# Both heads of a local-attention pair in one score stage, maxima subtracted by a matmul, late expert weights staged by GpSimd

**Trace summary.** One profiled execution on the slowest core, in us unless ns is written; L12 is line 12 of the kernel. 1 busy time (PEld: TensorE's weight loads), 2 busy tenths in 40 slices (PEclk: granted clock), 3 DMA queues, 4 the chain that ended last, 5 costly groups with the idle time before them and its releaser, 6 DMA issues.

```text
span 913.9 us, 13606 instructions; the slowest of 8 cores (902.4 to 913.9 us)
## 1 busy us (share of the span) xinstructions
PE 725.9 (79%) x5102; PEld 500.1 (55%) x5102; DVE 586.4 (64%) x1443; ACT 397.8 (44%) x891; POOL 205.9 (23%) x224
## 2 busy tenths in 40 slices
PE   5000278998996779999998989789878996889998
PEld 4000265666565555656676546555555484457777
DVE  4999957664758887378546556664754467655553
ACT  1300024665665435456544454245334522644442
POOL 3454546323500415053100000000000120011111
PEclk9555599998999969699999999989998998999999
DMA  7950000000000000000010000110011011000000
GB/s 188 315 174 0 0 1 1 1 1 1 1 1 1 1 1 1 0 1 1 2 36 21 17 2 2 36 36 2 2 41 32 2 32 36 6 1 1 1 1 12
DMA packets 18770, 23.10 MB, mean 25 GB/s; under 512 B 4496, under 2 KB 15504, under 8 KB 18448
## 3 DMA queue, kind: packets, MB, share of 16 engines
q1 hardware_dynamic: 18704, 22.23, 8.3%
HBM read 15.47 MB, written 0.26 MB: 17 GB/s over the span
## 4 chain that ended last, share of the span: by engine, by line
PE 50%; DVE 32%; ACT 6%; SPq 4%; issue 4%; DMA 2%; POOL 2%; DVEq 1%; POOLq 0%; ACTq 0%
PE psum L483 9%; PE psum L1307 5%; DVE maxima L1165 5%; SPq L963 4%; PE psum L510 3%; PE psum L1379 2%; PE psum L491 2%; PE psum L1093 2%; DVE arena L686 2%; DVE arena L681 2%; PE psum L1068 2%; PE psum L1277 2%; DMA qk<-arena 2%; PE psum L1311 2%; PE psum L1341 2%
## 5 line engine op out<-in xcount | busy, mean ns | idle before, releaser
L483 PE MATMUL psum<-L0a_wqkv,ident 128*128 128x192 f32 x848 | 182.9, 357 | 5.7 <-DMA L0a_wqkv<-in_L0a_wqkv 5.7
L437 POOL TENSOR_TENSOR rstd<-mv,minus_half 128x2 f32<-128x2 f32 (+3 forms) x58 | 57.2, 993 | 526.8 <-DVE mv L415 398.8
L483 PEld LDWEIGHTS psum<-L0a_wqkv,ident 128*128 128x128 f32 x848 | 150.1, 207 | 27.7 <-issue 26.4
L1165 DVE TENSOR_REDUCE maxima<-psum 128x4 f32<-128x1024 f32 (+1 forms) x64 | 71.8, 1150 | 46.4 <-PE psum L1043 46.2
L491 PE MATMUL psum<-ident,tok 128*128 128x128 f32 x52 | 12.2, 322 | 96.9 <-DVE tok L664 88.6
L934 ACT ACTIVATE arena<-psum 128x512 f32<-128x512 f32 (+1 forms) x128 | 69.2, 570 | 45.4 <-PE psum L1093 45.1
L491 PEld LDWEIGHTS psum<-ident,tok 128*128 128x128 f32 x52 | 6.8, 160 | 103.3 <-DVE tok L664 87.8
L1450 ACT ACTIVATE arena<-psum,maxima 128x128 f32<-128x128 f32 (+1 forms) x128 | 49.2, 391 | 31.0 <-DVE maxima L1518 30.5
L1307 PE MATMUL psum<-arena 64*128 64x128 f32 (+1 forms) x256 | 57.0, 347 | 3.0 <-ACT arena L1436 3.0
L1478 POOL TENSOR_TENSOR arena<-arena,minus_half 128x8 f32<-128x8 f32 x32 | 54.8, 1712 | 2.7
L1307 PEld LDWEIGHTS psum<-arena 64*128 64x128 f32 x256 | 36.4, 203 | 20.5 <-issue 9.6
(11 more groups left out here) (423 smaller groups left out, 1641.3 us busy)
## 6 DMA issues: line engine op xcount, KB each, us to landing
qk<-arena SPq DMA_DIRECT2D x96, 64.0 KB
L1f_w<-in_L1f_w SPq DMA_DIRECT2D x2, 2048.0 KB, 14.8
L0f_wqkv<-in_L0f_wqkv SPq DMA_DIRECT2D x2, 768.0 KB, 8.0
L3b_dec<-in_L3b_dec SPq DMA_DIRECT2D x1, 768.0 KB, 8.4
L0f_w<-in_L0f_w SPq DMA_DIRECT2D x2, 341.0 KB, 7.7
L0a_w<-in_L0a_w SPq DMA_DIRECT2D x2, 256.0 KB, 6.3
L0f_wo<-in_L0f_wo SPq DMA_DIRECT2D x2, 256.0 KB, 7.5
L2f_w<-in_L2f_w SPq DMA_DIRECT2D x2, 256.0 KB, 8.6
```

Source lines behind the costliest of these rows:

```text
L437: pool.tensor_tensor(rstd[s][:, 0:n], mv[s][:, 0:n, 1], minus_half[:, 0:n], ALU.pow)\
L483: pe.matmul(bank(s, quiet[s], 192, 320), w["ident"][:], w["L0a_wqkv"][:, 0:192], start=True, stop=True, skip_group_check=True)
L1165: dve.tensor_reduce(maxima[s][:, at:at + 4].rearrange("p (i h) -> p h i", h=2), psum[s][:, first * BANK:(first + 2) * BANK].rearrange("p ( ...
```

**Old kernel.**

| what | value |
|---|---|
| median of 3 runs | 915.63 us |
| profiled execution | 915.67 us, its span 913.9 us (core 1) |
| spans of the cores | 902.4 to 913.9 us |
| PE busy | 725.9 us (79%), of it fillers (L483) 182.9 us |
| DVE busy | 586.4 us (64%) |
| ACT busy | 397.8 us (44%) |
| POOL busy | 205.9 us (23%) |
| chain that ended last | PE 50%, DVE 32%, ACT 6%, SPq 4%, issue 4%, DMA 2%, POOL 2% |

**Task.**

```python
# local attention: window 64, 8 heads of 64, float32
sim = einsum('bhwid,bhwjd->bhwij', bq * 8.0, [window before, own window] of k)
sim = where((i < j) | (i > j + 64) | (j == -1), -max, sim)
out = einsum('bhwij,bhwjd->bhwid', softmax(sim), [window before, own window] of v)
# full attention: 16 heads of 8
out = softmax(q @ k.T * scale) @ v
```

**Change tried.**

- Local attention: `scores` is one stage per pair. The matmuls of the two heads alternate, and so do the row halves of the array; the four mask matmuls go in two turns, of which each has both row halves and both column halves (diagonal). It waits for the exponentials of both heads of the pair before; it raises `s_ready` once per head, at the head's last mask. `turn_probs` transposes three full 128x128 blocks per head instead of two full ones and one of 64 rows, into 768 columns instead of 640; `weigh` reads them at other offsets.
- Full attention: the parts lie on other partitions of `qk` (partition 8h + c for product c), so one transfer places both halves: 6 of 128 KB per slot and attention, 48 in all. Transfers 2 and 4 go ahead of 1 and 5, and VectorE's two copies for them ahead of its two subtractions. `chunk` uses 64 rows instead of 48. The transfers of the maxima are gone: `unit` has one more matmul, of `sel3` with the turned maxima (two in the causal attention), which adds the negated maxima. The waits of chunks 2 to 7 are a stage of their own (`clear`).
- Experts: GpSimd stages the late weights of both matrices, 14 copies per slot and layer, with one load of registers.
- TURNS and WARM are new throughout. The entries of WARM are 424 before and 475 after.

```diff
-        LOC_TENSOR = loc_order("S0a S0b S1a S1b T0 S2a W0 S2b T1 S3a W1 S3b T2 O0 W2 T3 O1 W3 O2 O3")
+        LOC_TENSOR = loc_order("S0 S1 T0 W0 S2 T1 W1 S3 T2 O0 W2 T3 O1 W3 O2 O3")
...
                 if pair > 0:
-                    pe.wait_ge(*sig("probs_made", s).next(pe))
+                    pe.wait_ge(*sig("probs_made", s).next(pe, 2))
...
                 for o, q0, k0, n in ((0, 0, 0, P), (P, P, 64, LOOK)):
-                    pe.matmul(d[:, o:o + n], qT[r, at + q0:at + q0 + P], kT[r, at + k0:at + k0 + n], start=o == 0, stop=False,
-                              skip_group_check=True)
-                for half in range(2):
-                    r, rows_, unit_ = quarter(hh, half)
-                    last = pe.matmul(d[rows_, 0:P + LOOK], unit_, w["band_qk"][r, half], start=False, stop=True,
-                                     skip_group_check=True)
-                last.then_inc(*sig("s_ready", s).up())
+                    for hh in range(2):
+                        r = slice(64 * hh, 64 * hh + 64)
+                        pe.matmul(bank(s, hh, n, o), qT[r, at + q0:at + q0 + P], kT[r, at + k0:at + k0 + n], start=o == 0, stop=False,
+                                  skip_group_check=True)
+                for turn in range(2):
+                    for hh in range(2):
+                        r, rows_, unit_ = quarter(hh, (hh + turn) % 2)
+                        last = pe.matmul(bank(s, hh)[rows_, 0:P + LOOK], unit_, w["band_qk"][r, (hh + turn) % 2], start=False,
+                                         stop=True, skip_group_check=True)
+                        if turn == 1:
+                            last.then_inc(*sig("s_ready", s).up())
...
-                    o = psum[s][:, 2 * BANK + hh * (LOOK + P):2 * BANK + (hh + 1) * (LOOK + P)]
-                    pe.transpose(o[:, 0:P], pr[:, hh, 0:P], w["ident"][:])
-                    pe.transpose(o[:, P:LOOK], pr[0:64, hh, P:2 * P], w["ident"][0:64, 0:64])
-                    last = pe.transpose(o[:, LOOK:LOOK + P], pr[:, hh, 2 * P:3 * P], w["ident"][:])
+                    o = psum[s][:, 2 * BANK + hh * PROB:2 * BANK + (hh + 1) * PROB]
+                    for at, block in ((0, 2), (P, 0), (2 * P, 1)):
+                        last = pe.transpose(o[:, at:at + P], pr[:, hh, block * P:(block + 1) * P], w["ident"][:])
...
-            for hh in range(2):
-                r = 64 * hh
-                placed = sig("placed", s)
-                placed.raised += 16
-                sp.dma_start(qk[s][part_rows(r, c)].rearrange("p i side n -> p i (side n)"),
-                             part_row(parts, c)[r:r + 64, :]).then_inc(placed.sem, 16)
+            placed = sig("placed", s)
+            placed.raised += 16
+            sp.dma_start(qk[s][c:c + 121:8].rearrange("p i side n -> p i (side n)"),
+                         part_row(att_split(s)[2], c)).then_inc(placed.sem, 16)
...
-                if pair % 4 == 0 and hh == 0:
-                    pe.wait_ge(*sig(f"max_placed{pair // 4}", s).next(pe, 32))
...
+                tops = att_rows(s, pair // 4)[r]
+                if a.causal:
+                    for kt in range(TT):
+                        pe.matmul(bank(s, hh, SEQ - kt * P, kt * SEQ), max_row(hh, pair), tops[:, kt * P:SEQ], start=False, stop=False,
+                                  skip_group_check=True)
+                else:
+                    pe.matmul(bank(s, hh).rearrange("p (kt q) -> p kt q", kt=TT), max_row(hh, pair),
+                              tops.unsqueeze(1).to_broadcast([64, TT, SEQ]), start=True, stop=False, skip_group_check=True)
...
+                    stage_late(pool, s, layer, g, "up_used", lambda b, at: pool.tensor_copy(late_up[b], w1[:, bass.ds(at, BANK)]))\
+                        .then_inc(*sig("late_up", s).up())
...
+                    stage_late(pool, s, layer, g, "down_used", lambda b, at: pool.tensor_copy(late_down[b], w2[:, bass.ds(at, BANK)]))\
+                        .then_inc(*sig("late_down", s).up())
```

More of the change, by code:

```diff
@@ L64 @@
 PAIRS = len(PARTS_Q)
-PARTS = 8 * PAIRS
 class Signal:
@@ L1093, in unit @@
                     last = pe.matmul(bank(s, hh, SEQ - q0, kt * SEQ), ks[r, pair, kt * P:(kt + 1) * P], qs[r, pair, q0:SEQ],
-                                     start=not a.causal and kt == 0, stop=kt == 1, skip_group_check=True)
+                                     start=False, stop=kt == 1, skip_group_check=True)
                 last.then_inc(*sig("st_ready", s).up())
@@ L1109, in att_tensor @@
             for step, stage, n in ATT_STEPS:
+                if stage == "chunk" and n >= 2:
+                    for s in (yield step):
+                        clear(s, n)
                 for s in (yield step):
@@ L1362, in loc_tensor @@
                     if stage == "scores":
-                        scores(s, pair, hh)
+                        scores(s, pair)
                     elif stage == "turn":
```

151 lines of the change are left out of this document (67 added, 84 removed), and 25 rows, old and new, of the table WARM.

**After the run.** Run time went down by 3.5%.

The changed kernel takes 882.7 us (median, 879.9 to 884.1) where the kernel before, on the same chip, takes 915.6: a ratio of 0.9645 (95% interval 0.9606 to 0.9685), 33 us less. The forecast was 887.

What follows compares the result with a forecast made beforehand. PE with some slack was taken to bound the local stretch, latencies the full attentions and experts. 915.7 - 20 (local) - 13 (placing) + 8 (maxima) - 4 (experts) = 886.7, so 887 us; likeliest case 872 to 902, overall range 864 to 913.

Steps and rivals of the forecast that it cites:

- the likeliest case: Whole kernel: the forecast of 887 us, with its own range of 872 to 902 and a chance of 0.48.
- the local stretch: Local attention and L0b, 125 to 465 us: 340 us become about 320, 20 us saved.
- the rest: Outside the local stretch: placing -13, maxima +8, experts -4 us, together -9.
- Score stage and turns: Local attention: 1.07 us per score pair, 0.75 us per turn of the probabilities; 29 and 16 us of PE's time saved.
- the ledger: Local stretch: real work 219 us, fillers 70 (71 more fillers cost 23), empty time 31 as before; 320 us in all.
- Rival A: Local stretch: a slot's own chain becomes the bound, giving 5 us instead of 20; 902 us, chance 0.20.
- Placing: Full attention, q and k transfers: six issues of 0.6 us; 20 to 32 us spared, half of the middle credited, 13.
- an issue of 0.43 us: Placing q and k: 16 partitions use all 16 engines, issues fall to about 0.43 us; some 2 us more, not summed.
- Maxima by a matmul: Full attention units: one more matmul in each of 128 units costs 8 us; bounds 3 and 26.
- Experts: Late weights staged by POOL at 1.04 us a copy: 4 us credited; from 4 lost to 12 gained.
- Rival C: Local stretch: with thinner PE work the granted clock falls to 0.75, deciding from about 0.79; 924 us, chance 0.13.
- estimate of 15 us of waits: Experts: POOL's copies and DVE copies hold each other up, one meeting in four; little on the chain, credit unchanged.

Runs made afterwards that it cites:

- e3: The changed kernel with the four score passes of one head ahead of the other head's four, masks still behind both: 883.7 and 883.8 us.
- e8: The changed kernel with the score stage in two blocks, each head's masks right behind its own passes: 900.1 us, 0.9819 of the kernel before.
- e1: The kernel before with only the joint score stage for both heads, in the old orders and fillers: 941.9 us, 1.0273 of the kernel before.
- e2: The kernel before with the joint score stage and six full transposes, in the old orders and fillers: 930.0 us, 1.0153 of the kernel before.
- e6: The kernel before with the joint score stage, old orders, and three fillers in each empty turn of the second head: 938.4 us, 1.0240.
- e9: The changed kernel with each q and k transfer split into two row halves, 12 issues per slot attention instead of 6: 933.4 us, 1.0188 of before.
- e10: The changed kernel with the maxima's matmul made twice in every unit of the three attentions without a causal mask: 898.3 us, 0.9775 of before.
- e11: The changed kernel with each of POOL's 56 copies of the late expert weights made twice: 898.6 us, 0.9813 of the kernel before.
- e5: The changed kernel with every filler left out, orders and work as they are: 933.0 us, 1.0182 of the kernel before.
- e7: The kernel before with one filler more at each of 49 places in the local stretch and L0b: 921.9 us, 1.0064 of before.
- e4: The changed kernel with the third block of each head turned by a 64-row transpose again: 882.7 us.

**Why the forecast came near, and where its steps failed.**

The time was inside the likeliest case's own range, 4 us under the forecast. That is better than its steps deserve: the forecast had 20 us from the local stretch and 9 from the rest, the fastest cores show 16 (12 for the slot behind) and 22, 38 in all. The two errors, of opposite sign, leave 9 us; and the stretch of slow clock in L2a, which costs the slowest cores 14 us and which the forecast didn't have, hides a part of these, so that the time shows 33. That is luck.

**Score stage and turns: the sizes right, the reason not.** 1.02 us for 1.07 forecast, 0.71 for 0.75. The reason given (heads in turn) is not the one that acts: e3 and e8 show that it is the masks, moved behind both heads. And the masks were priced as two pairs, the second without a new start; all four ran together, which made up for the passes taking 0.75 us instead of 0.69.

**The local stretch: near, but the ledger's terms were off.** That it is 321 us long where 320 were forecast says nothing, as the two cuts lie at different points. Like for like it gives 16.4 us on the fastest core, 12.3 for the slot behind, where 20 were forecast; the slowest cores, with clocks of 0.92 and 0.98, are 30 us apart at the first chunk. Fillers came to 73 us for 70. Real work fell by 60 where 43 were forecast. The two stages by their measured sizes give 48 of it (32 times 0.96 and 0.53 us; the forecast's own 29 and 16 add up to 45, not to 43). The clock, which the ledger had left as it was, doesn't carry the other 12 alone: up to the first chunk of the fastest cores, whose clocks there are 0.96 and 0.98, real work fell by 58 us all the same (261 to 203). About 5 us of that are matmuls of the slot behind (16 passes each of L1355 and L1341, six transposes) that the new orders put after this chunk; the rest stays open. And empty time grew by 15 where none was forecast: that term ate what the work gave more. "PE still 90% busy" was wrong: 86%. Rival A's bound, the slot's own loop, has come in part (L1450 and L1528 on the chain, the scores nearly off it) without taking the gain.

**That the edit carries its gain by itself: wrong.** The step treated the new orders as a cost (71 fillers) laid on a saving. e1, e2 and e6 show that in the old orders, with the joint stage in the first head's place, there is no saving: e1 is 26 us slower and e2 14. The orders are a part of the edit.

**Placing: the mechanism right, the size wrong.** Issue 0.58 us for 0.6, six in 4.3 us, issue and landing 34 us of the chain for "under 35". But half of the spared time was credited, 13 us, because "PE already runs the other slot's work beside fillers"; in e9 PE's gap grows by 2.8 us in each slot attention where the last issue comes 3.5 us later, so most of it is on the path, and the clock falls behind the gaps: 42 us by the fastest core, 51 by the time. That is the price of undoing the part in orders derived for it, not a measure of what it gave: 42 us exceed even the 38.4 of the whole change. The gain of placing by itself was not measured. The step that the prediction drew from the Trainium skill (DMA: Bandwidth & Descriptors, Why a DMA increments its semaphore by 16 and not by 1), an issue of 0.43 us once 16 partitions take part, did not come: 0.58 us for the double transfer in the changed kernel, 0.60 for the split one in e9.

**Maxima by a matmul: under-priced.** Charged 8 us for the whole change, against 12 to 16 for one more such matmul in three of the four attentions (e10). That is the price of a second matmul, not a measurement of the first. The forecast's "13 if the halves of a pair overlap" assumed pairs; three stages in four hold one head only.

**Experts: each row off, the sign not shown.** POOL's copy takes 0.61 us (0.56 from start to start), not 1.04:

```profile
511.44 3.39 POOL L1920 COPY L0f_wqkv<-L1f_w 128x512 f32 x6 [9.98 <-issue]
```

```profile
515.04 1.09 PE L1099 MATMUL psum<-ident,arena 128*128 128x128 f32 x8
516.06 1.06 PE L1821 MATMUL psum<-L0f_wqkv,arena 128*32 128x512 f32 x8
```

The fourth copy ends at 513.7 (511.44 + 3 x 0.56 + 0.61), 2.3 us before PE takes it at 516.06, so "about when PE takes it" was wrong; yet e11 shows that the reserve is thin, and that the rstd behind the copies is the sharper wait. Whether the move to POOL gained or lost by itself was not run.

**The rest of the stretch.** The three steps summed to -9 and the fastest cores show 38.4 - 16.4 = 22 us. With placing worth more, the maxima costing more and the orders refitted, the runs give no single split of these 22. The largest fall on the chain here, DVE's maxima from 43.6 to 19.6 us, has no term in the forecast's sum at all, and no run takes it by itself.

**Rival C** stayed away in the changed kernel and appeared in two experiments: 0.78 without fillers, 933 us, and 0.84 in the second stretch of e9 (slowest core). The point from which it was to decide, 0.79, is about where e5 lies.

**What to carry to other kernels.**

Price an edit together with the order that it needs: the same shorter stage was worth 17 us in orders derived for it and cost 26 in the old ones. A standstill of PE can cost more than its length (23 us more of them came to 42 in e9 on the fastest core), so a transfer that PE waits for deserves more than its own time in the sum, and fillers pay in some places only: without any the changed kernel loses 50 us (e5), and 16 us more of them in the kernel before cost 6 (e7). Compare fastest cores and step times as well as the kernel's time: in e4 7 us more of work took the place of the 14 us that L2a's clock costs the slowest core.

**What the runs showed of the hardware.**

- Matmuls on the two row halves overlap in both orders tried (in turn, and head behind head in e3), but not with the 64x64 bf16 masks between the heads (e8: 1.99 us for 1.02). Four 64x64 matmuls of 320 columns, one in each quarter, start within 10 ns.
- Two cores with the same instructions, 0.03 us apart at 666 us, got different clocks from 666 us on; the price was 14 us.
- One DVE operation took nearly twice as long beside a POOL copy. L449 (L448 before, ns min/median/max) in the kernel before, with no such copies, and in the changed one:

```profile
L448 DVE TENSOR_SCALAR inner<-resid,mv,rstd x56: 304/341/348, 129.3 to 900.0; 128x128 f32<-128x128 f32 x56
```

```profile
L449 DVE TENSOR_SCALAR inner<-resid,mv,rstd x56: 336/344/632, 128.9 to 864.1; 128x128 f32<-128x128 f32 x56
```

Eight of the 56 lie at 0.61 to 0.63 us, and these eight are the ones that start while one of POOL's late copies runs. DVE's copies out of PSUM at the same time (L1987) keep their 0.42. The Trainium skill (SBUF — State Buffer, Who interferes with whom) says that copies and tensor-scalar operations of DVE in a two-port mode and GpSimd shut one another out for the whole instruction; by that rule, the trace agrees. The prediction's estimate of 15 us of waits was far too high: these eight lost 0.26 to 0.29 us each, 2.2 us in all.
